# The place of VectorE's residual sum in the self-attention steps of a fused cross-attention, self-attention and expert kernel

**Profiler page.** How to read it: one execution, slowest core, us unless ns; L and a number is a source line. 1 busy time by engine, 2 the same in 40 slices (tenths; PEclk the granted TensorE clock), 3 DMA queues, 4 the chain that set the end, 5 groups by cost and what they waited for, 6 DMA issues and landing times.

```text
span 1999.3 us, 35332 instructions
## 1 busy us (share of the span) xinstructions
PE 1779.2 (89%) x12177; PEld 1598.5 (80%) x12177; DVE 1247.3 (62%) x2937; ACT 797.4 (40%) x1669; POOL 650.4 (33%) x497
## 2 busy tenths in 40 slices
PE   6899999999999767888988888988888897999998
PEld 6789888898888666777877777877777786888887
DVE  4467777777776835555555545655544556777776
ACT  4344443444433433434433434433433423544443
POOL 0011111111101234334324434324434422665565
PEclk8899999999999978999998989999989997999999
DMA  4001011010110311111111111111111123111200
GB/s 154 1 25 38 24 34 35 25 34 24 37 34 26 133 27 38 35 33 43 30 35 38 34 31 42 30 38 35 34 36 38 34 56 103 32 32 33 63 11 22
DMA packets 102354, 80.41 MB, mean 40 GB/s; under 512 B 9600, under 2 KB 100868, under 8 KB 101764
## 3 DMA queue, kind: packets, MB, share of 16 engines
q1 hardware_dynamic: 102276, 79.41, 13.8%
HBM read 41.62 MB, written 16.78 MB: 29 GB/s over the span
## 4 chain that ended last, share of the span: by engine, by line
PE 63%; DVE 10%; issue 8%; POOL 6%; SPq 5%; ACT 4%; DMA 4%; DVEq 0%; POOLq 0%; ACTq 0%
PE b_out L487 17%; PE b_score L487 17%; PE b_proj L487 16%; PE b_pv L487 7%; SPq L375 5%; DMA mask_rot<-qT 3%; PE b_pv L709 3%; POOL keys L1676 2%; ACT keys L915 2%; PE b_misc L487 2%; DVE keys L1423 1%; POOL prob L1659 1%; POOL mask_rot L1670 1%; DVE U L1227 1%; DVE summed L1377 1%
## 5 line engine op out<-in xcount | busy, mean ns | idle before, releaser
L487 PE MATMUL b_out<-weights,U 128*128 128x512 f32 (+1 forms) x2048 | 427.0, 365 | 97.7 <-DVE summed L1377 97.7
L487 PEld LDWEIGHTS b_out<-weights,U 128*128 128x128 f32 x2048 | 339.4, 204 | 176.6 <-issue 96.0
L487 PE MATMUL b_proj<-hT,weights 128*128 128x256 f32 x3456 | 440.8, 287 | 33.9 <-ACT k_sq L990 32.3
L487 PEld LDWEIGHTS b_proj<-hT,weights 128*128 128x128 f32 x3456 | 424.7, 193 | 40.6 <-ACT k_sq L990 38.8
L1659 POOL TENSOR_TENSOR prob<-prob,sm 128x512 f32<-128x512 f32 x128 | 143.0, 1137 | 674.2 <-DVE sm L1347 394.8
L487 PEld LDWEIGHTS b_score<-keys,qT 128*128 128x128 f32 x2048 | 249.8, 193 | 4.6
L487 PE MATMUL b_score<-keys,qT 128*128 128x64 f32 (+1 forms) x2048 | 247.3, 274 | 0.0
L915 ACT ACTIVATE U<-b_pv 128x512 fp32r<-128x512 f32 x256 | 140.0, 595 | 213.5 <-PE b_pv L487 212.5
L1227 DVE TENSOR_TENSOR U<-b_pv,U 128x512 fp32r<-128x512 f32 x256 | 164.2, 682 | 73.1 <-ACT U L915 73.1
L915 ACT ACTIVATE PT<-b_pv 128x512 fp32r<-128x512 f32 x128 | 69.7, 595 | 332.2 <-PE b_pv L709 332.2
L1227 DVE TENSOR_TENSOR PT<-b_pv,PT 128x512 fp32r<-128x512 f32 x128 | 82.5, 685 | 163.9 <-ACT PT L915 163.3
(11 more groups left out here) (152 smaller groups left out, 2562.3 us busy)
## 6 DMA issues: line engine op xcount, KB each, us to landing
mask_rot<-qT SPq DMA_DIRECT2D x256, 64.0 KB, 2.0
xin<-in_x_dram SPq DMA_DIRECT2D x16, 256.0 KB, 2.8
res<-in_x_dram SPq DMA_DIRECT2D x16, 256.0 KB, 2.9
x_scratch<-summed SPq DMA_DIRECT2D x32, 128.0 KB, 2.0
y_scratch<-ln_out SPq DMA_DIRECT2D x32, 128.0 KB, 2.1
xin<-y_scratch SPq DMA_DIRECT2D x16, 256.0 KB, 2.7
res<-y_scratch SPq DMA_DIRECT2D x16, 256.0 KB, 2.8
mask_rot<-keys SPq DMA_DIRECT2D x64, 64.0 KB, 2.0
```

Of the source, the lines that this page charges most:

```text
L487: return nc.tensor.matmul(dst, lhsT, rhs, start=start, stop=stop, skip_group_check=True)
```

**Timings so far.**

- time, median of 3 runs: 1993.02 us (1992.95 to 1993.3)
- the profiled execution's own time: 2001.16 us
- its span in the profile: 1999.3 us
- busy: TensorE, VectorE, ScalarE, GpSimd: 89%, 62%, 40%, 33%
- self-attention's steps, from the span's start: about 700 to 1690 us
- TensorE busy, 100 to 300 us (cross-attention): 198.96 of 200 us, granted clock 1.00
- TensorE busy, 1100 to 1300 us (self-attention): 169.72 of 200 us, granted clock 0.94

**Reference program.**

```python
x = x + xattn(layernorm(x), ctx, mask)        # 16 heads, 8 kv heads, head size 128
h = rmsnorm(layernorm(x), ln1_w)              # then self-attention, 16 heads, 4 kv heads
q, k, v = rmsnorm(h @ wq), rmsnorm(h @ wk), h @ wv
q, k = rope(q), rope(k)                       # first 64 of 128: t*cos + rotate_half(t)*sin
attn = softmax(where(causal, q @ k.T / sqrt(128), min))
x1 = layernorm(x) + (attn @ v) @ wo           # the residual sum
out = x + x1 + moe(rmsnorm(x1))               # 8 experts, top 2
```

**Patch.** In the self-attention steps VectorE's order is changed; no operation is added, removed or altered. In an odd step, blocks 0 and 1 used to be turned ahead of the lower half of U's first part, and block 2 right behind it; now block 0 is turned ahead of it, then come the residual sum, block 1, the second part of U and block 2. In an even step the key scaling moves from ahead of the residual sum to behind it. Cross-attention keeps its order.

```diff
@@ def step(ph, it, t), VectorE
                 if more:
                     softmax_sum(ph, n + 1, (t + 1) % STEPS)
                 if ph == SELF and there:
-                    turn(ahead, gi, slot, range(2) if t % 2 else range(3, ROTS))
+                    turn(ahead, gi, slot, range(1) if t % 2 else range(3, ROTS))
                     if t % 2 == 0:
                         v_low(ahead, slot)
                 if ph == CROSS and t % 2 == 0 and is_there(ahead + 1, GROUPS):
                     norm_group(ahead + 1, 1 - slot, it + 2)
                 u_low(ph, n, 0)
-                if ph == SELF and there:
-                    if t % 2:
-                        turn(ahead, gi, slot, range(2, 3))
-                    else:
-                        k_scale(ahead, slot)
                 before_ = (t - 1) % STEPS, it - (1 if t == 0 else 0)
                 ch = None
                 if type(n) is not int or n > 0:
                     ch = tail_sum(ph, n - 1, *before_)
+                if ph == SELF and there:
+                    if t % 2:
+                        turn(ahead, gi, slot, range(1, 2))
+                    else:
+                        k_scale(ahead, slot)
                 u_low(ph, n, 1)
+                if ph == SELF and there and t % 2:
+                    turn(ahead, gi, slot, range(2, 3))
                 if ch and ph == CROSS:
                     tail_norm(ch, *before_)
```

**Outcome.** Change in run time: -5.6%.

| | before | after |
|---|---|---|
| time, median of 4 runs each | 1992.99 us (1989.49 to 1993.3) | 1878.91 us (1878.5 to 1883.36) |
| the profiled execution's own time, and its span | 2001.16 us, 1999.3 us | 1879.14 us, 1877.3 us |
| mean granted clock of the profiled execution | 0.949 | 0.98 |

The ratio is 0.9436, with a 95% interval of 0.9419 to 0.9454: 114 us less. The forecast was 1887 us, with a range of 1868 to 1925.

What follows compares the result with a forecast made beforehand. TensorE in self-attention was taken as bound, waiting mostly for VectorE's residual sum: 1993 - 106 (odd steps) - 4 (even steps) = 1883 us, plus 4 us for new waits: 1887 us, range 1868 to 1925.

Steps and rivals of the forecast that it cites:

- What bound the kernel: Self-attention: most of TensorE's waiting is for VectorE's residual sum, which frees b_out; 94.4 us in 28 waits.
- the other waits there: Self-attention: TensorE's waits other than for the residual sum are about 1 us each and stay untouched.
- The odd step: Self-attention's 14 odd steps: shorter wait for the sum plus clock regained, about 7.6 us each, 106 us together.
- 5.4 us of wait: Odd step: the sum no longer stands behind the copy, so TensorE's 5.64 us wait before b_out falls to about 0.2.
- 2.3 us of clock: Odd step: without the gap, the 16 products after it, 5.46 us against 3.09, give 2.3 us back, less in some groups.
- the remaining 0.2 us: Odd step: TensorE's wait for the sum left before b_out after the change, about 0.2 us.
- The even step: Self-attention's 14 even steps: the sum's 1.09 us wait shrinks, U's later lower half leaves 0.3 us gain each, 4 us together.
- The allowance of 4 us for new waits: Whole kernel: 4 us added to the summed 1883 us for small new waits, giving 1887 us.
- the copy for the third product: Odd step: the swapped copy of qT, for which the third cosine product waits, still lands when it did before.
- The strongest way to the other side: Rotation's copies limit, saved time lost at next softmax; U adds 0.7 us per even step: 2003 us; slower by over 0.2%: 0.02.
- GpSimd's part: Odd step: GpSimd takes up the second cosine product's sum only after 1060, so moving that product later costs nothing.

**Why the prediction was right, and where its sizes were off.**

**What bound the kernel: right.** It was said that most of what TensorE waits for in self-attention is VectorE's residual sum, which frees the single bank b_out. That wait was 94.4 us in 28 waits before and is gone from self-attention's steps after. It was also said that the other waits there are about 1 us each. Within the steps they are; at the edges of the phase there are single waits of up to 11.1 us, which the change leaves as they are. The main cause of the 114.1 us is that in 14 odd steps VectorE no longer stands ahead of the third cosine product until its copy lands, 6.67 us in the step shown, with the sum behind it. With this half of the change alone the kernel took 1884.11 us against 1991.81 us, 107.7 us less. A kernel that moved the sum ahead of only the third product (and of the key scaling) took 1880.17 us, the same as the whole change, so the second product's place plays no part that can be measured.

**The odd step, forecast at 7.6 us: 7.7 us.** It was taken as 5.4 us of wait and up to 2.3 us of clock, and 7.7 us is what a step gained with the odd half of the change alone (107.7 us over 14 steps). The wait went altogether, 5.6 us, since the sum now ends 0.15 us before TensorE is done with its products into b_pv; the remaining 0.2 us that was allowed for isn't there. That leaves 7.7 - 5.6 = 2.1 us for the clock. With the gap filled by products that nothing uses, and the sum as late as before, the kernel before became 22.4 us faster, 1.6 us a step. In that kernel one later even step lost 2.7 us to a longer wait and a low clock after it; without this loss it is 1.8 us a step. So the clock is worth about 1.8 of the 2.1 us, and the other 0.3 us was not traced. The forecast drew its 2.3 us from a single gap, one of the six longest of 14, after which 16 products took 5.46 us; in all 14 they took 5.08 us in the mean, 2.0 us above the undisturbed 3.07 us, and in the trace of the kernel with only the even half of the change 4.84 us, 1.8 us above. The step's total came out so near because a wait taken 0.2 us too short and a clock term taken too large cancel; that part is luck.

The granted clock after the gap was 0.50 in the step shown of the kernel before (0.50 to 0.66 over the odd steps) and 1.00 in the same place after the change. The Trainium skill, "TensorE: Matmul & The Clock Gate", section "What's actually happening", says that the chip sets TensorE's clock by how busy it has been, at one of two levels, 1.2 or 2.4 GHz. The trace agrees: 0.50 behind 5.6 us without products, and 1.00 behind the same stretch with products in it.

**The even step, forecast at 0.3 us: 0.5 us.** It was said that the lower half of U, now behind the key scaling, would give back most of the 1.1 us that TensorE waited for the sum. The mechanism was right and its size was off: with the even half alone the kernel took 1984.53 us, 7.3 us less over 14 steps. TensorE now waits 0.6 us a step for U (8.4 us in 14 waits). The forecast had U's lower half end 7.95 us after TensorE began b_out's second part (1035.3 - 1027.35); it ended after 7.66 us (1048.62 - 1040.96). The sum began 3.10 us after that start (1044.06), the key scaling followed it without idle time and U's lower half followed the key scaling. The transposes began after 7.81 us, where they began after 8.34 us before (1035.69 - 1027.35): 0.53 us sooner.

**The allowance of 4 us for new waits was not needed.** It was said that the copy for the third product lands when it did before. It landed 0.45 us sooner: the product that waits for it began 7.90 us after b_out's second part (1024.68 - 1016.78), where it was 8.35 us before (1063.30 - 1054.95). It still waits for its copy, 0.90 us, but the sum no longer stands behind it. The strongest way to the other side, that the rotation's chain of copies is itself the limit and gives 2003 us, did not come about: TensorE's list of waits in self-attention holds no copy after the change, and the only new wait in it is that for U.

**GpSimd's part: not quite as forecast, without a cost.** It was said that GpSimd adds to the result of the second cosine product so late that moving this product costs nothing. In the trace GpSimd waits 0.69 us for it, since the product took 1.69 us beside a GpSimd product that began 0.15 us ahead of it; the third, which began 0.04 us ahead of a GpSimd product (1024.72), took 0.69 us, and then it was GpSimd's that took 1.78 us where the one above took 1.28. The Trainium skill, "SBUF — State Buffer", section "Who interferes with whom", says that a VectorE instruction with two inputs in SBUF contends with a GpSimd instruction that reads SBUF, and that the pair of ports that they share is an exclusive lock. The times agree: GpSimd's product ended at 1022.03 (1020.75 + 1.28), VectorE's at 1022.59 (1020.90 + 1.69), 0.56 us later. Measured from the start of b_out's second part, GpSimd's addition began after 5.95 us (1022.73 - 1016.78), where it was 5.77 us before. With the product back ahead of U's lower half the total was the same (1880.17 us).

**What to carry to other kernels.**

Where an engine off the critical path frees the only buffer of the one on it, look at what stands ahead of that instruction in its fixed order: not the longest instruction counts but one that waits for a late event. A wait of TensorE is worth more than its length if the clock falls behind it; here 5.6 us of wait cost 7.7 us, while waits of about 1.1 us cost only themselves in the even steps. And a wait taken from one result can pass to the next in the same queue, as in the even step, where 1.1 us became 0.6 us.

**What was not expected of the hardware.**

In the 14 even steps of the kernel before TensorE waited 1.1 to 1.2 us, and the 16 products after the wait took 3.04 to 3.10 us. After 5.6 us of idle time they took 4.40 to 5.46 us in the same trace. How much the same gap costs thus differs by 1.1 us from step to step.

The length of a wait does not by itself say what it costs. In the first even step of self-attention TensorE waits 1.35 us for U in the kernel after as well as in the one with the second cosine product back ahead of U, but the products into b_out that follow took 4.62 us at a granted clock of 0.61 in the first and 3.10 us at 1.00 in the second (each time the two rows of the timeline and the stretch by engine):

```profile
786.24 1.54 PE L487 MATMUL b_pv<-PT,V 64*128 64x256 f32 x12 [1.35 <-DVE U L1227]
787.72 4.62 PE L487 MATMUL b_out<-weights,U 128*128 128x512 f32 x16
787.80:792.20 4.40, 4.40 (x17) 3.78 (x18) 2.53 (x4) 0.62 (x2) 1.50 (x2) 0.61 0.02 4
```

```profile
786.92 1.55 PE L487 MATMUL b_pv<-PT,V 64*128 64x256 f32 x12 [1.35 <-DVE U L1227]
788.40 3.10 PE L487 MATMUL b_out<-weights,U 128*128 128x512 f32 x16
788.40:791.50 3.10, 3.10 (x19) 2.72 (x19) 2.61 (x4) 0.69 (x2) 1.60 (x2) 1.00 0.00 0
```

The profiled execution of the kernel before lay 8 us above the median. The gaps' cost explains little of that: 4 to 7 us of it were lost ahead of the first odd step, whose products into b_out began at 817.25 us there and at 810.39 to 813.46 us in the traces of the other five kernels. Why they were lost was not looked into.
